# Adjacency loads of a two-layer graph attention kernel: packets of 8 KB in place of 16 KB

**Profile.** The page is one execution under the profiler, slowest core; times in us unless marked ns, Lnnn a source line. Parts: engine busy times, 40 slices in busy tenths (PEclk is TensorE's granted clock), DMA queues, the critical chain, the costliest instruction groups (busy, mean ns, idle before and its releaser), DMA issues.

```text
span 851.2 us, 21810 instructions; the slowest of 8 cores (846.7 to 851.2 us)
## 1 busy us (share of the span) xinstructions
PE 726.7 (85%) x9383; PEld 695.8 (82%) x9383; DVE 633.5 (74%) x1097; ACT 661.2 (78%) x723; POOL 163.3 (19%) x215
## 2 busy tenths in 40 slices
PE   2799897888797889999877879999999879897893
PEld 0688797777786889899876769999999878897893
DVE  5999967657575577967665567886787558988977
ACT  3877787866877679889876668989998867998952
POOL 4876301002111020102010020100210011020011
PEclk9799999999999999999999999999999999999997
DMA  8999999999999999999999999999999999999700
GB/s 147 85 88 88 85 88 87 87 84 87 87 86 87 87 87 88 85 88 86 89 86 79 87 87 85 86 84 88 88 87 87 88 87 86 80 87 86 70 2 12
DMA packets 20543, 70.99 MB, mean 83 GB/s; under 512 B 3552, under 2 KB 3680, under 8 KB 20320
## 3 DMA queue, kind: packets, MB, share of 16 engines
q0 software_dynamic: 18432, 67.12, 94.2%
q1 hardware_dynamic: 1472, 2.36, 0.8%
q10 hardware_dynamic: 544, 0.13, 0.1%
HBM read 270.66 MB, written 0.26 MB: 318 GB/s over the span
## 4 chain that ended last, share of the span: by engine, by line
DMA 51%; DVE 18%; PE 16%; ACT 7%; issue 6%; POOL 1%; DVEq 0%; SPq 0%; POOLq 0%; ACTq 0%
DMA adj_sb<-adj_t 50%; PE acc L585 16%; ACT minus_sb L733 7%; DVE plus_sb L857 5%; DVE minus_sb L850 4%; DMA x_sb<-x_rows 1%; DVE stage L915 1%; DVE plus L1033 1%; DVE stage L898 1%; DVE stage L912 1%; DVE minus L864 1%; DVE stage L872 1%; DVE stage L1038 0%; DVE uv L1142 0%; DVE stage L911 0%
## 5 line engine op out<-in xcount | busy, mean ns | idle before, releaser
L733 ACT ACTIVATE minus_sb<-u_rows,uv 128x1024 int8<-128x1024 f32 (+1 forms) x576 | 562.9, 1045 | 105.0 <-PE acc L585 96.8
L585 PE MATMUL acc<-plus,plus_sb 128*128 128x195 bf16 x4480 | 437.9, 250 | 92.0 <-DVE plus_sb L857 88.2
L585 PEld LDWEIGHTS acc<-plus,plus_sb 128*128 128x128 fp8e4 x4480 | 383.8, 98 | 117.2 <-issue 110.7
L585 PE MATMUL acc<-minus,minus_sb 128*128 128x130 f16 x4544 | 313.7, 222 | 0.0
L585 PEld LDWEIGHTS acc<-minus,minus_sb 128*128 128x128 fp8e4 x4544 | 287.3, 98 | 0.5
L850 DVE TENSOR_TENSOR minus_sb<-minus_sb,adj_sb 128x1024 int16<-128x1024 int16 x224 | 162.8, 729 | 147.6 <-DMA adj_sb<-adj_t 138.4
L408 POOL DMA_DIRECT2D adj_sb<-adj_t x112 | 58.0, 518 | 593.9 <-DVE plus_sb L857 580.2
L857 DVE TENSOR_TENSOR plus_sb<-adj_sb,minus_sb 128x1024 int16<-128x1024 int16 x224 | 158.1, 708 | 14.2 <-PE acc L585 13.8
L733 ACT ACTIVATE minus_sb<-u_rows,other_uv 128x1024 int8<-128x1024 f32 x48 | 51.9, 1142 | 11.0 <-PE acc L585 8.1
L850 DVE TENSOR_TENSOR minus_sb<-minus_sb,own_adj 128x1024 int16<-128x1024 int16 x60 | 49.5, 831 | 6.2 <-ACT minus_sb L733 4.4
L857 DVE TENSOR_TENSOR plus_sb<-own_adj,minus_sb 128x1024 int16<-128x1024 int16 x56 | 40.6, 725 | 8.2 <-PE acc L585 8.2
(11 more groups left out here) (176 smaller groups left out, 383.9 us busy)
## 6 DMA issues: line engine op xcount, KB each, us to landing
adj_sb<-adj_t POOLq DMA_DIRECT2D x112, 512.0 KB, 28.9
own_adj<-adj_t POOLq DMA_DIRECT2D x16, 512.0 KB, 35.8
x_sb<-x_rows SPq DMA_DIRECT2D x1, 1024.0 KB, 12.1
x_sb<-x_rows SPq DMA_DIRECT2D x1, 768.0 KB, 8.4
x_sb<-x_rows SPq DMA_DIRECT2D x1, 256.0 KB, 6.2
out<-stage SPq DMA_DIRECT2D x1, 256.0 KB, 2.9
a_row<-a_row ACTq DMA_DIRECT2D x1, 64.0 KB, 6.9
w_t_sb<-w_t ACTq DMA_DIRECT2D x2, 16.0 KB, 8.2
```

What stands on the lines that cost most here:

```text
L585: ins = nc.tensor.matmul(acc[:, bank + b // per_bank, place:place + cols], masks[:, j, column:column + P], parts[:, first + j, :, :].rearr ...
L733: ins = nc.scalar.activation(rows_view(t, minus_slot(t))[:, j, :], row, ACT.Sign, bias=v)
```

**Old kernel.**

| | before |
|---|---|
| median of 3 runs | 850.03 us (849.69 to 850.05) |
| the profiled execution's own time | 852.96 us |
| its span, slowest core | 851.2 us (cores 846.7 to 851.2) |
| mean granted TensorE clock | 0.963 to 0.979 |
| busy: PE, DVE, ACT, POOL | 85%, 74%, 78%, 19% |
| queue of the adjacency loads | 18432 packets, 67.12 MB, 94.2% |
| read from HBM | 270.66 MB |

**Computes.**

```python
def _L0_gnn_ref(h, adj, a):                      # slope 0.2, ends in relu
    e = h @ a[:D, :] + (h @ a[D:, :]).T
    e = jnp.where(e > 0, e, 0.2 * e)
    attention = jax.nn.softmax(jnp.where(adj > 0, e, MASK_VAL), axis=1)
    return jax.nn.relu(attention @ h)
# _L1_gnn_ref: the same with h = x @ W, slope 0.01, and elu at the end
x = _layernorm(x + _L0_gnn_ref(x, adj, L0_gnn_a))          # x (8192, 64) f32
x = _layernorm(x + _L1_gnn_ref(x, adj, L1_gnn_W, L1_gnn_a))   # adj (8192, 8192) int32, 0 or 1
```

**Patch.** A partition's 16 KB are read as two packets of 8 KB, and the host stores each load in another order: ahead of it 16 pieces of 16 KB lay side by side for one row of packets, now 16 pieces of 8 KB do. The bytes, the partition that each goes to, the number of loads and the waits are the same.

```diff
@@ load(n)
-                pool.dma_start(to.rearrange("p j i -> p (j i)").bitcast(FP8),
-                               adj_t[n * P:(n + 1) * P, :].rearrange("(k e) x -> e k x", e=16))\
+                pool.dma_start(to.rearrange("p j i -> p (j i)").bitcast(FP8).rearrange("p (c x) -> p c x", c=2),
+                               adj_t[n * P:(n + 1) * P, :].rearrange("(k c r) (s x) -> (r s) k c x", c=2, r=8, s=2))\
                     .then_inc(adj_loaded[n % LOADS], 16)
@@ kernel()
-            "adj_t": np.ascontiguousarray(adj_t.reshape(GROUPS * BATCHES, 16, P // 16, JB * GN).transpose(0, 2, 1, 3))
-            .reshape(GROUPS * BATCHES * P, JB * GN),
+            "adj_t": np.ascontiguousarray(adj_t.reshape(GROUPS * BATCHES, 16, P // 16, 2, JB * GN // 2)
+                                          .transpose(0, 2, 3, 1, 4)).reshape(GROUPS * BATCHES * P, JB * GN),
```

**After the run.** Run time went up by 0.96%.

The changed kernel took 858.87 us (856.82 to 859.83, 4 runs), the kernel before beside it 850.04 us. The ratio is 1.0096, 95% interval 1.0082 to 1.0111: slower by about 1%. That is 8.2 us by the ratio (0.0096 x 850.04); the medians differ by 8.8 us. The change made things worse, where a small gain was the likeliest case of the forecast.

The account below looks back on a forecast made before the run. The prediction took the adjacency stream through full DMA engines to bound the kernel: 771 us of stream plus about 80 us of start and tail. From 850 us it took off 2 us, giving 848 us, range 836 to 864 us.

Parts of the forecast that it names:

- The adjacency stream bounds the kernel: Whole kernel: DMA engines are full at 86 and 87 GB/s written, and 67.12 MB take 771 us.
- start and tail: The part of the 850 us outside the adjacency stream's 771 us, about 80 us.
- Small packets are no slower by the byte, so the fixed cost is hidden: Adjacency loads: 20.9 GB/s an engine against 21.7 in x's queue, so 1024 added packets an engine cost nothing.
- Shorter runs over 128 KB serve the memory slightly better, 2 us less: Adjacency reads: runs over 128 KB rather than 256 KB gain 0.3% of 771 us, 2 us.
- The way to the other side: Adjacency packets: fixed cost not hidden, 1024 x 25 ns is 26 us, giving 876 us; slower by over 0.2%: 0.32.
- GpSimd's longer issue stays hidden: Load issue on GpSimd: may need twice the 518 ns, hidden as loads are issued some 28.9 us before landing.

**Why the prediction was wrong.**

**The outcome and its cause.** The change made the kernel 0.96% slower (858.87 us against 850.04), because it doubles the number of packets, and each packet carries a fixed cost in DMA engines that are busy without a break. With 8 KB packets in the old spacing, 16 KB apart, the kernel lost 0.88%, the same within the error. With 4 KB packets, three times as many added, it lost 3.41%. That is 8.0 ns of the kernel's time for each packet added to an engine in the change (8.2 us / 1024), and 9.4 ns with 4 KB (28.9 us / 3072). By the Trainium skill's page "DMA: Bandwidth & Descriptors", section "Why small descriptors are slow (HBM only)", a packet costs about 3 cycles beside one cycle for each 32 bytes. An estimate from that page: 3 on 512 cycles of a 16 KB packet is 0.6%, some 4 ns of the packet's 624 ns, or 4.5 us of the 771 us that 67.12 MB take at 87 GB/s. The measured cost is larger, 20 ns in the shortest packets (below) and 8.2 us in the time, and the measurement decides.

**"The adjacency stream bounds the kernel": right.** The DMA share was 1.02 before in a stretch where VectorE waits and in one where TensorE is 98% busy. With 4 KB packets the rate fell to 84 GB/s in both kinds of stretch. The packet records show it best: whatever the stream took, the rest of the span stayed the same (profiled executions, mean of the eight cores).

| packets and their order | first to last adjacency packet | rest of the span |
|---|---|---|
| 16 KB, as before | 798.0 us | 51.4 us |
| 16 KB, as before, each load handed over 0.45 us later | 792.0 us | 51.8 us |
| 8 KB, the change | 801.0 us | 51.6 us |
| 8 KB, 16 KB apart | 801.5 us | 51.1 us |
| 4 KB, side by side | 821.1 us | 51.3 us |

The first row is of an execution 2.9 us above its kernel's median. The prediction's parts of the 850 us were not these: it had 771 us of stream at the full rate and about 80 us of start and tail. Its sum went by the whole 850 us, so this did not move the forecast.

**"Small packets are no slower by the byte, so the fixed cost is hidden": the step that failed.** It set the adjacency queue's 20.9 GB/s an engine beside 21.7 GB/s in the queue that brings x, "with packets of 1.6 KB on average". Three things were wrong with that.

First, 21.7 rests on a share printed as 0.8%, which is rounded by 6%. The packet records give 115 us in place of 109, thus 20.5 GB/s, on the core that was read, and 15.8 to 19.8 GB/s on the other seven. On core 0 the share is 1.1%:

```profile
core 0 of [0, 1, 2, 3, 4, 5, 6, 7], span 850.6 us
...
q1 hardware_dynamic: 1472, 2.36, 1.1%
```

Second, no such small packet brings x. Of the 2.36 MB, 2.10 go in 384 packets of 2, 6 and 8 KB; most of the others are the 256 B packets of the output at the end. Third, x is not cast on the way, comes over another kind of queue, and is read in the first 18 us, largely before the adjacency stream starts at about 10 us. Averages of two such queues mix the cost of a packet with the waiting at the memory. The packet records keep the two apart, by the shortest packet and the mean (all eight cores, adjacency packets alone; the kernels before, changed and with 4 KB packets):

| packet read | shortest | mean | 16 KB in such packets, shortest | mean less shortest, for 16 KB |
|---|---|---|---|---|
| 16 KB | 624 ns | 778 ns | 624 ns | 154 ns |
| 8 KB | 322 ns | 399 ns | 644 ns (2 packets) | 153 ns (2 packets) |
| 4 KB | 172 ns | 212 ns | 688 ns (4 packets) | 159 ns (4 packets) |

The shortest time for 16 KB grows by about 20 ns a packet, and the part above it stays at 153 to 159 ns. The shortest is no rare case: 41% of the 16 KB packets and 82% of those of 4 KB took it within 2%. With 8 KB it is 322 ns in every order of the addresses that was run. Smaller packets did not shorten the part above, and the fixed cost came on top. The trace before had a part of this in it: most of a packet's 778 ns is its own 624 ns, so the memory was not the only limit. Whether the 20 ns arise in the reading, the cast or the writing was not tried.

**"Shorter runs over 128 KB serve the memory slightly better, 2 us less": wrong.** Side by side lost 0.96% and 16 KB apart 0.88%, with overlapping intervals; no gain from lying side by side is to be seen. The order isn't without effect in general: 16 KB packets in natural order, the engines 128 KB apart, took 860.06 us, 1.18% more, with the number of packets unchanged.

**The way to the other side, 26 us if nothing is hidden: right in kind, too large in size, and its price partly luck.** It took 25 ns a packet from a queue of packets of at most 512 B; that is their whole time, data and waiting included. The shortest adjacency packets show a fixed 20 ns, the queue's engine time rose by 17 ns an added packet, and 8.0 ns of it reached the time. The rest is covered as the recorded times of packets overlap more (share 1.04 after, 1.02 before). How an engine overlaps them the runs do not show.

**"GpSimd's longer issue stays hidden": right.** Its issue went from 518 to 684 ns. Handing each load over 0.45 us later, with nothing else changed, gave a ratio of 0.9995.

**The range.** 836 to 864 us held 858.87 us; the direction was what missed. Slower by over 0.2% had a chance of 0.32, against 0.38 for faster. A fixed cost that shows in part should have been the likeliest case, since no row promised a gain.

**What to carry to other kernels.**

Where DMA engines are full from start to end, ask first how many packets a change adds, even at 8 and 16 KB: here each one cost 8 to 9 ns of the kernel's time, and a better order of the addresses would have had to pay for that. To see whether a packet has a fixed cost under contention, compare the shortest packets of two sizes in queues of the same kind, not averages of two queues that ran at different times. Before a queue's average is used, look at the sizes of its packets, at the other cores, and at the rounding of a small share. To part the number of packets from their order, make one kernel that changes only the number.

**What the runs showed of the hardware.**

- A fixed cost is visible at large packets: 624, 2 x 322 and 4 x 172 ns for the same 16 KB read and cast to 4 KB, and 850, 859 and 878 us for the kernel.
- The uncast packets of x and of the output took 15 ns (256 B), 81 ns (2 KB), 232 ns (6 KB) and 307 ns (8 KB) at the shortest, in the kernel before. An estimate from these: the same 0.037 ns a byte as the adjacency packets, but a fixed cost of about 6 ns in place of 20. Whether the cast or the kind of queue makes the difference the runs do not show.
- The DMA share rose to 1.07 while the rate fell from 87 to 84 GB/s. A share over 1 is no sign of more work done; read the rate beside it.
- With 16 KB packets in natural order, each engine in its own 128 KB, the kernel lost 1.2% with the packets' number and size unchanged. The slowest core's span varied: 851.6 us in one run and 858.1 to 859.4 us in the three others.
- Packets of 8 KB in natural order took 860.88 us, only 0.8 us more than whole ones in that order, and 3.8 us more in the mean of the cores' spans. Why the two costs don't add is open.
- In the stretch from 120 to 220 us of the kernel before, each of the eight cores wrote 86 or 87 GB/s, thus read 344 to 348 GB/s. The Trainium skill's page "HBM Reference", section "Specifications (TRN2)", gives about 358 GB/s as a core's share of the memory of a pair; the trace stays under it. Yet the packet's fixed cost still counted in the kernel's time.
